# Fused attention stage of a macaron block: q, k and z transposes in the misc banks, the gate product first in a step, GpSimd alone subtracting the row maximum

## The chip, the cores and the metric

The kernel runs on one core of a Trainium2 chip (trn2). The metric is device time in microseconds (us) of the whole launch. Engines are named as in the profile: PE is TensorE, PEld its weight loads, DVE is VectorE, ACT is ScalarE, POOL is GpSimd, SP is SyncE, which issues the DMAs.

## The reference

```python
x = x + 0.5 * ffn(layernorm(x))       # x: 4096 tokens of 256 numbers, fp32
x = x + attention(layernorm(x))
x = x + 0.5 * ffn(layernorm(x))       # the same weights again

def attention(x):                     # groups of 64 tokens, 16 heads of 16
    q, k, v = split(x @ w_qkv)
    q, k = rmsnorm(q, ln_w), rmsnorm(k, ln_w)
    att = softmax(causal(q @ k.T / sqrt(16)))
    return (att @ v) @ w_proj

def ffn(x):                           # 8 routed experts, top 2, capacity 640, and a shared expert
    routed = sum over the chosen experts of weight * (silu(x @ rg) * (x @ ru)) @ rd
    shared = silu(x @ sg) * (x @ su) @ sd          # 256 -> 2048 -> 256
    return shared + routed
```

## The kernel before

**Arithmetic.** Every fp32 product is three fp32r products: each operand is split into a rounded high part and the low rest (names that end in h and l: `zh`, `zl`), and high*high, high*low and low*high are summed in PSUM. ACT makes the high part (a cast), DVE the low part (a subtraction).

**Stages.** Each FFN has three phases, `s0` and `s1` (the two halves of the shared expert, 8 blocks of 512 tokens) and `e` between them (16 expert blocks). A block is 8 chunks of 128 inner columns. A chunk is a *gate* product (6 matmuls of 128x512), a silu on ACT, an *up* product (6 matmuls), `h_product` on DVE (their product, `h_s`), `h_high` on ACT, the low part on DVE (`fused_low`), and a *down* product (12 matmuls of 128x256).

**The fused stage.** The last phase of the first FFN (`s1`), the attention and the first two blocks of the second FFN (`s0`) run together in 40 steps, `fused_step(s)`, one function for each engine. A step works two chunks, n and n+1, of one block (so a block is four steps, c = 0, 2, 4, 6 its first chunk). A tile of 128 tokens of the attention goes through a pipeline over five steps (`LAG`): *stats* in step t+4 (layer norm, giving `azn`), *z* in t+5 (qkv product, rms norm of q and k, transposes of q and k, their high and low parts `qkh` and `qkl`), *keys* in t+6 (scores, mask, row maximum, subtraction, exponential in `p_s`), *probs* in t+7 (transposes of the probabilities, `ph` and `pl`, product with the values `vv`, division) and *out* in t+8 (transpose, projection, sum into `x`). So a middle step works at five tiles at once. Within an engine the order is the order of the code; engines meet at semaphores only.

**Banks.** PSUM has four pairs of banks: `gate_up_p`, `out_p` (down), `quad` (all of the attention but one operation) and `misc` (transposes of the probabilities, and the transposes, router and routing products that prepare the second FFN's blocks, in steps from 24 on).

**PE's order before** in a middle step with c not 0: `z_transpose` (waits until `outputs` of DVE has read `quad`), `y_transpose`, gate n, `project`, `qkv`, down n-1, `prob_transposes`, up n, `head_transposes` (q and k), gate n+1, `scores` (waits until DVE has made `qkl` from `quad`), up n+1, `values` (waits for the mask), down n. With c = 0 down n-1 stands ahead of `project`, since the next operation on DVE is `add_shared`, the sum of the finished block.

**DVE** makes the low parts, the sums, the norms, the mask, the maxima, half of the subtraction of the row maximum (`subtracted`, heads 8 to 15; POOL does heads 0 to 7), and `outputs` (two reductions of the value product and a multiplication). **ACT** casts, takes silu and the exponential; these two need different tables, so a step has two ACT_TABLE_LOADs. **q and k through DRAM:** SP writes `qkh` and `qkl` to `heads_d` with eight DMAs, waits until they have landed, and loads `k_t` and `q_t` with two DMAs each (512 KB for q and 512 KB for k), for the scores of the next step.

Of the kernel before, what the change touches and what calls it, by code (L numbers as in the profile page):

```python
# [28 lines left out]
def program(nc, x_in, w_qkv, ln_w, w_proj, router_w, rg, ru, rd, sg, su, sd, out):  # L29
# [24 lines left out]
    VDEEP = 3  # L54
    PARTS = 4
    HALF_HEADS = C // P * 4
# [5 lines left out]
    with ExitStack() as ctx:  # L62
# [9 lines left out]
        def sem(name):  # L72
# [4 lines left out]
        heads_d = dram("heads_d", [2, 2, HALF_HEADS, PARTS, HD, C], F32)  # L77
# [79 lines left out]
        q_t = sb("q_t", [P, NH // 2, 3, GROUP], F32R, att)  # L157
# [17 lines left out]
        ssq = sb("ssq", [P, 2], F32, att)  # L175
        qke = sb("qke", [P, 2], F32, att)
# [20 lines left out]
            aw_in aw_h aw_l av a_zn a_rs a_qke a_qr a_sub0 a_sub1 a_t a_zh a_zl a_qk a_v a_sq a_qn a_s  # L197
# [99 lines left out]
        HALF = 8  # L297
# [42 lines left out]
        def _(pe):  # L340
# [147 lines left out]
            def z_transpose(t):  # L488
                pe.wait_ge(sm["a_zn"], t + 1)
                wait(pe, sm["a_qn"], t)  # L490
                wait(pe, sm["a_masked"], t - 1)
                for k in range(KC):
                    last = pe.transpose(quad[:, 0, k * P:(k + 1) * P], azn[:, k * P:(k + 1) * P], ident[:, :])
                last.then_inc(sm["a_t"], 1)
# [12 lines left out]
            def qkv(t, out):  # L507
                pe.wait_ge(sm["a_zl"], t + 1)
                wait(pe, sm["a_vl"], t)
                for dst, c0, c1, done in ((quad[:, 0, :], 0, 2 * C, "a_qk"), (quad[:, 1, 0:C], 2 * C, 3 * C, "a_v")):  # L510
# [5 lines left out]
            def head_transposes(t):  # L516
                pe.wait_ge(sm["a_qn"], t + 1)
                for j in range(2):
# [5 lines left out]
            def prob_transposes(t):  # L524
                pe.wait_ge(sm["a_exp"], t + 1)
                wait(pe, sm["a_pl"], t)
                for j in range(NH // 2):
# [4 lines left out]
            def scores(t, z, out):  # L532
                pe.wait_ge(q_in[t % 2], 32 * (t // 2 + 1))
                pe.wait_ge(k_in[t % 2], 32 * (t // 2 + 1))
                if z is not None:
                    pe.wait_ge(sm["a_qkl"], z + 1)
                    pe.wait_ge(sm["a_vl"], z + 1)
                if out is not None:
                    pe.wait_ge(sm["a_o"], out + 1)
                for j in range(NH // 2):  # L540
                    o = (j % 4) * P
                    for g, rows in ((1, P), (0, GROUP + 2)):
                        own = slice(GROUP * g, GROUP * g + GROUP)
                        last = pe.matmul(quad[0:rows, j // 4, o:o + P].rearrange("p (r c) -> p r c", r=2),  # L544
                                         q_t[:, j, g:g + 2, :].rearrange("p a c -> p (a c)")[:, 0:rows],
# [16 lines left out]

            def fused_step(s):
                f, phase, b, c = fused_chunk(s)
                z, keys, probs, out = (tile_at(s, stage) for stage in ("z", "keys", "probs", "out"))
# [3 lines left out]
                uses = [u for (uf, *key), u in use.items() if uf == 1 and key[0] in "TRM" and key[1] != "e"  # L569
                        and (STEPS_OF[1][key[-1]]["M" if key[0] == "M" else key[0]] < (pb, c))]  # L570
                if c == 0:
                    ready(f, phase, b)
                last_tiles, early_down = z is None, z is None or out is None or c == 0
# [12 lines left out]
                if out is not None:  # L586
# [3 lines left out]
                if early_down:  # L590
                    up(n, b % 2, c, buf, SB)
                else:
                    down_of(*chunk_before(f, phase, b, c))
                if probs is not None:
                    if uses:
                        pe.wait_ge(sm["misc_free"], max(uses) + 1)
# [11 lines left out]
                if any(block_at(pf, step, pb, c) is not None for step in ("T", "R", "M")):  # L608
                    wait(pe, sm["a_pl"], probs + 1 if probs is not None else upto(s, -LAG["probs"]))
                    prep(pf, pb, c)  # L610
# [7 lines left out]
                prep(pf, pb, c + 1)  # L618

            def fused():  # L620
                for s in range(FSTEPS):
                    if s == LAG["z"]:
# [46 lines left out]
        def _(act):  # L669
# [83 lines left out]
            def heads_high(t):  # L753
# [3 lines left out]
                nc.scalar.copy(qkh[:, :, :], quad[:, 0, :].rearrange("p (j c) -> p j c", j=2)).then_inc(sm["a_qkh"], 1)  # L757
# [11 lines left out]
            def fused_step(s):  # L769
                f, phase, b, c = fused_chunk(s)  # L770
                z, keys, probs, out = (tile_at(s, stage) for stage in ("z", "keys", "probs", "out"))
# [7 lines left out]
                if z is not None:  # L779
                    act.wait_ge(sm["a_t"], z + 1)  # L780
                    wait(act, sm["a_v"], z)
# [974 lines left out]
```

## Time and profile before

| | |
|---|---|
| time of the launch, median of 3 runs | 2177.05 us (2170.78 to 2178.43) |
| profiled execution, its own time | 2165.33 us |
| its span in the trace | 2163.6 us |
| PE busy | 2092.3 us (97%) |
| DVE busy | 1407.0 us (65%) |
| ACT, POOL busy | 954.3 us (44%), 400.5 us (19%) |
| granted PE clock | 0.998 |

A busy share is that of the whole span. Matmuls are pipelined, with modelled ends, so PE counts as busy somewhat longer than its work holds the next one up: what PE loses is read from the starts of its operations and from its waits. The 30 steps whose scores start from 727.4 us to 1286.1 us are the middle of the fused stage.

### The profile page before, as it was taken

The numbers are of one execution on the slowest core, as the hardware profiler recorded it, in microseconds if no ns is written. First come the engines' busy times: TensorE is split into PE (matmuls) and PEld (weight loads), VectorE is DVE, ScalarE is ACT, GpSimd is POOL, SyncE is SP. The second block draws the span as 40 slices with busy tenths as digits, with TensorE's granted clock in tenths as the row PEclk, the third lists the DMA queues.
The fourth block names the chain that finished last, engine by engine and source line by source line (L and its number), as shares of the span: only waits on it lengthen the run. The fifth ranks groups of instructions, "written<-read, shape, count | busy, mean of one in ns | idle before, by whom it ended". The sixth has DMA issues, their size and how long they took to land.

```text
span 2163.6 us, 37774 instructions
## 1 busy us (share of the span) xinstructions
PE 2092.3 (97%) x13844; PEld 1908.5 (88%) x13844; DVE 1407.0 (65%) x3140; ACT 954.3 (44%) x1878; POOL 400.5 (19%) x370
## 2 busy tenths in 40 slices
PE   8999999999999899999989899999999999999999
PEld 7888899999998777777777778888999999988888
DVE  7666556666664788888888887666466666633333
ACT  3333335545553555555555543333355555532222
POOL 3423211211121111111113222332112121200000
PEclk9999999999999999999999999999999999999999
DMA  9322125554454545554555552322244444441010
GB/s 276 108 98 82 49 82 130 146 135 97 106 121 152 148 107 136 130 131 111 137 132 146 135 129 63 122 65 74 68 99 107 112 104 102 112 135 57 32 59 20
DMA packets 329767, 235.48 MB, mean 109 GB/s; under 512 B 86649, under 2 KB 310317, under 8 KB 329584
## 3 DMA queue, kind: packets, MB, share of 16 engines
q1 hardware_dynamic: 311920, 211.70, 34.7%
q0 software_dynamic: 17664, 21.38, 5.6%
q8 instruction: 110, 1.80, 0.4%
q14 instruction: 73, 0.60, 0.1%
HBM read 137.87 MB, written 101.62 MB: 111 GB/s over the span
## 4 chain that ended last, share of the span: by engine, by line
PE 83%; DVE 9%; issue 4%; SPq 1%; DMA 1%; ACT 1%; POOL 0%; DVEq 0%; ACTq 0%
PE gate_up_p L345 28%; PE quad L345 24%; PE out_p L383 20%; PE misc L383 4%; PE quad L544 2%; DVE p_s L1170 2%; DVE y_s L1179 2%; DVE smax L1166 2%; PE misc L528 1%; PE misc L409 1%; PE quad L521 1%; PE misc L401 1%; PE misc L420 1%; PE misc L418 1%; DVE y_s L1184 1%
## 5 line engine op out<-in xcount | busy, mean ns | idle before, releaser
L345 PE MATMUL gate_up_p<-zh,w 128*128 128x512 f32 (+2 forms) x2368 | 710.9, 362 | 0.6 <-DVE zl L1331 0.5
L718 ACT CAST hh<-h_s 128x512 fp32r<-128x512 f32 (+2 forms) x511 | 276.1, 540 | 721.6 <-DVE h_s L1027 713.1
L345 PE MATMUL quad<-zh,w 128*128 128x512 f32 (+2 forms) x1728 | 482.0, 346 | 0.0
L345 PEld LDWEIGHTS gate_up_p<-zh,w 128*128 128x128 f32 x2368 | 429.9, 189 | 48.1 <-DVE zl L1331 0.9
L383 PE MATMUL out_p<-w,hh 128*128 128x256 f32 x2808 | 455.9, 281 | 0.8 <-DVE hl L1043 0.4
L345 PE MATMUL gate_up_p<-zl,w 128*128 128x512 f32 (+2 forms) x1184 | 422.0, 356 | 0.0
L383 PEld LDWEIGHTS out_p<-w,hh 128*128 128x128 f32 x2808 | 401.9, 189 | 19.6 <-DVE hl L1043 1.6
L1027 DVE TENSOR_TENSOR h_s<-gate_up_p,sg_s 128x512 f32<-128x512 f32 (+2 forms) x296 | 178.6, 603 | 252.3 <-PE gate_up_p L345 238.0
L1043 DVE TENSOR_TENSOR hl<-h_s,hh 128x512 fp32r<-128x512 f32 (+2 forms) x431 | 247.2, 573 | 135.9 <-ACT hh L718 120.6
L345 PEld LDWEIGHTS quad<-zh,w 128*128 128x128 f32 x1728 | 308.7, 188 | 24.5
L345 PE MATMUL quad<-zl,w 128*128 128x512 f32 (+2 forms) x864 | 295.6, 342 | 0.0
L1027 DVE TENSOR_TENSOR h_s<-quad,sg_s 128x512 f32<-128x512 f32 (+2 forms) x215 | 122.8, 571 | 198.8 <-PE quad L345 174.0
L1468 POOL DMA_INDIRECT y_d<-eo,tmeta x80 | 128.7, 1609 | 616.1 <-DVE eo L926 601.4
L345 PEld LDWEIGHTS gate_up_p<-zl,w 128*128 128x128 f32 x1184 | 223.8, 189 | 19.1
L707 ACT ACTIVATE sg_s<-gate_up_p 128x512 f32<-128x512 f32 (+2 forms) x296 | 156.3, 528 | 174.2 <-PE gate_up_p L345 172.6
L383 PE MATMUL out_p<-w,hl 128*128 128x256 f32 x1404 | 224.9, 279 | 0.0
L383 PEld LDWEIGHTS out_p<-w,hl 128*128 128x128 f32 x1404 | 192.3, 189 | 0.0
L345 PEld LDWEIGHTS quad<-zl,w 128*128 128x128 f32 x864 | 162.8, 188 | 11.4
L1445 POOL DMA_INDIRECT slots_d<-zn,slot_i x128 | 128.1, 1001 | 188.7 <-DVE zn L1020 145.5
L707 ACT ACTIVATE sg_s<-quad 128x512 f32<-128x512 f32 (+2 forms) x216 | 108.5, 502 | 116.3 <-PE quad L345 115.6
L701 ACT CAST w<-stage 128x384 fp32r<-128x384 f32 x256 | 131.0, 512 | 21.9 <-DMA stage<-in_L_ffn_rd 20.3
L949 DVE TENSOR_TENSOR w<-stage,w 128x384 fp32r<-128x384 f32 x256 | 140.5, 549 | 0.0
(188 smaller groups left out, 2483.5 us busy)
## 6 DMA issues: line engine op xcount, KB each, us to landing
stage<-in_L_ffn_rg SPq DMA_DIRECT2D x128, 128.0 KB, 2.7
stage<-in_L_ffn_ru SPq DMA_DIRECT2D x128, 128.0 KB, 2.8
stage<-in_L_ffn_rd SPq DMA_DIRECT2D x128, 128.0 KB, 3.0
heads_d<-qkh SPq DMA_DIRECT2D x128, 128.0 KB
heads_d<-qkl SPq DMA_DIRECT2D x128, 128.0 KB
k_t<-heads_d SPq DMA_DIRECT2D x64, 256.0 KB, 3.9
q_t<-heads_d SPq DMA_DIRECT2D x64, 256.0 KB, 4.8
slots_d<-empty SPq DMA_DIRECT2D x16, 662.5 KB, 6.7
```

The costliest lines, as they stand in the source:

```text
L345: last = pe.matmul(dst, a, b, start=(k == 0), stop=(k == 3 * n - 1))
L383: last = pe.matmul(out[:, j // 2, o:o + C], a[:, par, cols], w[:, hi, :], start=(c == 0 and i == 0 and j % 2 == 0), stop=(c == NCH - 1 and ...
L544: last = pe.matmul(quad[0:rows, j // 4, o:o + P].rearrange("p (r c) -> p r c", r=2), q_t[:, j, g:g + 2, :].rearrange("p a c -> p (a c)")[: ...
L701: nc.scalar.copy(W[buf_of(f, u)][:, 0, j, o:o + HALF_PIECE], stage[:, j % 2, o:o + HALF_PIECE]).then_inc(sm["wh_done" if o else "wh_half"], 1)
L707: nc.scalar.activation(sg_s[:, n % 2, 0:ncol], gate_p[bank_of(n)][:, 0:ncol], ACT.Silu).then_inc(sm["silu_done"], 1)
L718: nc.scalar.copy(hh[:, n % 2, 0:ncol], h_s[:, n % 2, 0:ncol]).then_inc(sm["hh_done"], 1)
L949: last = v.tensor_tensor(w[:, 1, j, cols], stage[:, j % 2, cols], w[:, 0, j, cols], ALU.subtract)
L1027: v.tensor_tensor(h_s[:, n % 2, 0:ncol], up_p[bank_of(n)][:, 0:ncol], sg_s[:, n % 2, 0:ncol], ALU.mult).then_inc(sm["h_done"], 1)
L1043: v.tensor_tensor(hl[:, n % 2, 0:ncol], h_s[:, n % 2, 0:ncol], hh[:, n % 2, 0:ncol], ALU.subtract).then_inc(sm["hl_done"], 1)
L1166: v.tensor_reduce(smax[:, :], p_s[:, :, :], AX, ALU.max).then_inc(sm["a_max"], 1)
L1445: g.indirect_dma_start(out=slots_d[f], out_offset=bass.IndirectOffsetOnAxis(ap=slot_i[:, c, t:t + 1], axis=0), in_=zn[:, k % 2, j, :], in_ ...
L1468: g.indirect_dma_start(out=y_d[f], out_offset=bass.IndirectOffsetOnAxis(ap=tmeta[:, q, j:j + 1], axis=0), in_=eo[:, par, j, :], in_offset= ...
```

## The change

- *q and k transposes:* `head_transposes` writes `misc` bank 0 instead of `quad` bank 0; `qkh` and `qkl` read there. `scores` then waits for `a_qn` (DVE has read q and k from `quad`) instead of `a_qkl`. On PE the transposes stand after gate n+1, directly ahead of the scores.
- *z transpose:* it writes `misc` bank 1 and moves from the start of a step to the end of the step before. Its high part on ACT stands behind the exponential, its low part on DVE at the end of that step.
- *The start of a step:* the gate product, then `y_transpose`, then (c = 0: down n-1) `prob_transposes`, which now wait also for the low part of z (`a_zl`), since both use `misc`; then `project`, `qkv`, up n, (c not 0: down n-1), gate n+1, `head_transposes`, `scores`.
- *Row maximum:* `subtracted` is gone from DVE; POOL subtracts all 16 heads in one instruction, and the exponential waits for one semaphore.
- *Exponential's table:* a 1-column exponential of a constant into `spare` stands ahead of the wait.
- *q's load:* one DMA for `q_t`, ahead of k's two, in a new layout with a zero column block after each head pair.
- *DVE's order:* `row_sums`, `inverse_sums` and `pl` stand ahead of `h_product(n)`; `fused_low(n)` ahead of `heads_low` and the mask.

```diff
@@ tensor engine
             def head_transposes(t, uses):
                 pe.wait_ge(sm["a_qn"], t + 1)
+                wait(pe, sm["a_pl"], t - 1)
+                wait(pe, sm["a_qkl"], t)
...
-                        last = pe.transpose(quad[:, 0, o:o + P], qk[:, j, k * P:(k + 1) * P], ident[:, :])
+                        last = pe.transpose(misc[:, 0, o:o + P], qk[:, j, k * P:(k + 1) * P], ident[:, :])
...
+            def prob_transposes(t, z, uses):
                 pe.wait_ge(sm["a_exp"], t + 1)
                 wait(pe, sm["a_pl"], t)
+                pe.wait_ge(sm["a_qkl"], z if z is not None else NT)
+                pe.wait_ge(sm["a_zl"], z + 1 if z is not None else NT)
...
             def scores(t, z, out):
-                pe.wait_ge(q_in[t % 2], 32 * (t // 2 + 1))
+                pe.wait_ge(q_in[t % 2], 16 * (t // 2 + 1))
                 pe.wait_ge(k_in[t % 2], 32 * (t // 2 + 1))
                 if z is not None:
-                    pe.wait_ge(sm["a_qkl"], z + 1)
+                    pe.wait_ge(sm["a_qn"], z + 1)
                     pe.wait_ge(sm["a_vl"], z + 1)
...
-                if z is not None:
-                    if out is not None:
-                        pe.wait_ge(sm["a_ysum"], out + 1)
-                    z_transpose(z)
-                if out is not None and not last_tiles:
-                    y_transpose(out)
                 loaded(f, phase, b, c)
                 gate(n, b % 2, c, buf, SB)
-                if out is not None and last_tiles:
+                if out is not None:
                     y_transpose(out)
                 if early_down:
                     down_of(*chunk_before(f, phase, b, c))
+                if probs is not None:
+                    prob_transposes(probs, z, uses)
                 if out is not None:
                     project(out)
                 if z is not None:
                     qkv(z, out)
-                if early_down:
-                    up(n, b % 2, c, buf, SB)
-                else:
+                up(n, b % 2, c, buf, SB)
+                if not early_down:
                     down_of(*chunk_before(f, phase, b, c))
-                if probs is not None:
...
-                    prob_transposes(probs)
-                if not early_down:
-                    up(n, b % 2, c, buf, SB)
-                if z is not None:
-                    head_transposes(z)
                 loaded(f, phase, b, c + 1)
                 gate(n + 1, b % 2, c + 1, buf, SB)
+                if z is not None:
+                    head_transposes(z, uses)
                 if keys is not None:
                     scores(keys, z, out)
...
                 down_of(f, phase, b, c)
...
+                if ahead is not None:
+                    z_transpose(ahead, uses_by(pf, pb, c + 1))
@@ scalar engine
                 h_high(n + 1, SB)
                 if keys is not None:
-                    act.wait_ge(sm["a_sub0"], keys + 1)
-                    act.wait_ge(sm["a_sub1"], keys + 1)
+                    nc.scalar.activation(spare[:, :], mhalf[:, 0:1], ACT.Exp)
+                    act.wait_ge(sm["a_sub"], keys + 1)
                     nc.scalar.activation(p_s[:, :, :], p_s[:, :, :], ACT.Exp, scale=float(HD) ** -0.5).then_inc(sm["a_exp"], 1)
+                if ahead is not None:
+                    act.wait_ge(sm["a_t"], ahead + 1)
+                    wait(act, sm["a_v"], ahead)
+                    nc.scalar.copy(azh[:, :, :], chunks(misc[:, 1, 0:C])).then_inc(sm["a_zh"], 1)
@@ vector engine
-            def subtracted(t):
...
+                if probs is not None:
+                    inverse_sums(probs)
...
+                    dve.wait_ge(sm["a_ph"], probs + 1)
+                    v.tensor_tensor(pl[:, :, :], pairs, ph[:, :, :], ALU.subtract).then_inc(sm["a_pl"], 1)
                 if z is not None:
...
+                h_product(n, SB)
+                if z is not None:
                     qk_normal(z)
                     values_low(z)
...
+                others(s - 1, 1)
+                fused_low(n)
                 if z is not None:
                     heads_low(z)
...
                     masked(keys)
-                fused_low(n)
-                if keys is not None:
                     highest(keys)
                 h_product(n + 1, SB)
-                if keys is not None:
-                    subtracted(keys)
                 banks(s)
                 if probs is not None:
                     outputs(probs)
                 fused_low(n + 1)
+                if ahead is not None:
+                    dve.wait_ge(sm["a_zh"], ahead + 1)
+                    v.tensor_tensor(azl[:, :, :], chunks(misc[:, 1, 0:C]), azh[:, :, :], ALU.subtract).then_inc(sm["a_zl"], 1)
@@ gpsimd
-                    g.tensor_tensor(p_s[:, 0:HALF, :], p_s[:, 0:HALF, :],
-                                    smax[:, 0:HALF].unsqueeze(2).broadcast_to([P, HALF, GROUP]), ALU.subtract).then_inc(sm["a_sub0"], 1)
+                    g.tensor_tensor(p_s[:, :, :], p_s[:, :, :],
+                                    smax[:, :].unsqueeze(2).broadcast_to([P, NH, GROUP]), ALU.subtract).then_inc(sm["a_sub"], 1)
@@ sync
+                sp.dma_start(q_t[:, :, 0, :].rearrange("p (x m) t -> p x m t", x=2 * KC).bitcast(F32),
+                             rows[0].rearrange("(m p) (x t) -> p x m t", p=P, t=GROUP)).then_inc(q_in[par], 16)
...
-                for g in range(2):
-                    mine = rows[0].rearrange("(m p) (c g t) -> g p c m t", p=P, c=KC, g=2)[g]
-                    sp.dma_start(q_t[:, :, 2 * g, :].rearrange("p (c m) t -> p c m t", c=KC).bitcast(F32),
-                                 mine).then_inc(q_in[par], 16)
```

PE before, where a middle step begins (c not 0): the end of down n, then z transpose, y transpose, the gate product, and the first rows of the projection.

```order
L383 MATMUL out_p<-w,hh 128x256 x4
L493 MATMUL quad<-ident,azn 128x128 x2
L499 MATMUL quad<-ident,y_s 128x128 x2
L345 MATMUL gate_up_p<-zh,w 128x512
L345 MATMUL gate_up_p<-zl,w 128x512
L345 MATMUL gate_up_p<-zh,w 128x512 x2
L345 MATMUL gate_up_p<-zl,w 128x512
L345 MATMUL gate_up_p<-zh,w 128x512
L345 MATMUL quad<-aw,yh 128x256 x2
```

PE in the changed kernel, the same place.

```order
L383 MATMUL out_p<-w,hh 128x256 x4
L494 MATMUL misc<-ident,azn 128x128 x2
L345 MATMUL gate_up_p<-zh,w 128x512
L345 MATMUL gate_up_p<-zl,w 128x512
L345 MATMUL gate_up_p<-zh,w 128x512 x2
L345 MATMUL gate_up_p<-zl,w 128x512
L345 MATMUL gate_up_p<-zh,w 128x512
L500 MATMUL quad<-ident,y_s 128x128 x2
L541 MATMUL misc<-ident,p_s 128x128 x8
L345 MATMUL quad<-aw,yh 128x256 x2
```

The z transpose is now that of the next step's tile, the gate product stands ahead of the y transpose, and the transposes of the probabilities have come forward to stand ahead of the projection.

ACT before, from the last cast of a step to the second silu of the next (hh is the cast of h, L807 the exponential, yh and azh the high parts of y and z, sg_s silu, L789 the squares of q and k).

```order
L718 CAST hh<-h_s 128x512
L807 ACT_TABLE_LOAD
L807 ACTIVATE p_s<-p_s 128x1024
L778 CAST yh<-quad 128x256
L782 CAST azh<-quad 128x256
L707 ACT_TABLE_LOAD
L707 ACTIVATE sg_s<-gate_up_p 128x512
L789 ACTIVATE qk,ssq<-quad 128x256 x2
L766 CAST vv<-quad 64x8x16 x4
L795 CAST ph<-misc 128x1024
L757 CAST qkh<-quad 128x512
```

ACT in the changed kernel, the same place.

```order
L728 CAST hh<-h_s 128x512
L811 ACT_TABLE_LOAD
L811 ACTIVATE spare<-mhalf 128x1
L813 ACTIVATE p_s<-p_s 128x1024
L817 CAST azh<-misc 128x256
L788 CAST yh<-quad 128x256
L717 ACT_TABLE_LOAD
L717 ACTIVATE sg_s<-gate_up_p 128x512
L793 CAST ph<-misc 128x1024
L799 ACTIVATE qk,ssq<-quad 128x256 x2
L776 CAST vv<-quad 64x8x16 x4
```

The table load now belongs to the 1-column exponential, which waits for nothing of the attention; the cast of z follows the exponential, ahead of that of y; the cast of the probabilities stands ahead of the squares.

## Rows read from the trace of the kernel before

**Rows 1.** The page, busy time by engine: us, share of the span, instructions.

```profile
PE 2092.3 (97%) x13844; PEld 1908.5 (88%) x13844; DVE 1407.0 (65%) x3140; ACT 954.3 (44%) x1878; POOL 400.5 (19%) x370
```

**Rows 2.** Busy time by stretch: 19 and 10 steps, one with c=4, one into c=0.

```profile
core 0: us, PE busy (x) PEld busy (x) DVE busy (x) ACT busy (x) POOL busy (x), PEclk, DMA share, GB/s
727.40:1084.30 356.90, 325.67 (x2166) 277.23 (x2166) 292.92 (x542) 187.63 (x362) 43.48 (x57) 1.00 0.50 127
1084.30:1286.10 201.80, 179.16 (x1191) 152.57 (x1191) 171.62 (x379) 107.49 (x201) 53.60 (x50) 0.99 0.53 136
783.85:802.40 18.55, 17.12 (x115) 14.61 (x115) 15.09 (x29) 9.87 (x20) 2.29 (x3) 1.00 0.46 114
802.40:821.60 19.20, 17.13 (x114) 14.48 (x115) 15.96 (x30) 9.91 (x20) 2.29 (x3) 1.00 0.61 166
```

**Rows 3.** Waits of PE's loads, those 19 steps: us in total, times, longest.

```profile
PEld quad L493 <- DVE y_s L1179: 17.9, 14, 1.3
PEld quad L544 <- issue: 13.2, 19, 1.0
```

**Rows 4.** The timeline, first half of a step: start us, us, engine, operation, idle before.

```profile
783.82 1.56 PE L544 MATMUL quad<-k_t,q_t 128*128 128x128 f32 x16 [0.18 <-issue]
...
785.22 0.44 PE L345 MATMUL gate_up_p<-zh,w 128*128 128x512 f32 x1
785.42 1.22 DVE L1160 TENSOR_TENSOR p_s<-quad,causal 128x1024 f32<-128x1024 f32 x1 [0.68 <-PE quad L544]
...
787.16 1.21 DVE L1166 TENSOR_REDUCE smax<-p_s 128x16 f32<-128x1024 f32 x1
...
788.45 1.05 POOL L1421 TENSOR_TENSOR p_s<-p_s,smax 128x512 f32<-128x512 f32 x1 [9.16 <-DVE smax L1166]
...
788.68 0.72 PE L383 MATMUL out_p<-w,hh 128*128 128x256 f32 x4
788.88 1.16 DVE L1170 TENSOR_TENSOR p_s<-p_s,smax 128x512 f32<-128x512 f32 x1
789.00 0.62 ACT L718 CAST hh<-h_s 128x512 fp32r<-128x512 f32 x1 [4.73 <-DVE h_s L1027]
...
790.12 1.28 ACT L807 ACT_TABLE_LOAD   x1 [0.49 <-DVE p_s L1170]
...
791.40 0.20 PEld L493 LDWEIGHTS quad<-ident,azn 128*128 128x128 f32 x2 [1.29 <-DVE y_s L1179]
...
791.41 1.06 ACT L807 ACTIVATE p_s<-p_s 128x1024 f32<-128x1024 f32 x1
...
792.67 0.38 ACT L782 CAST azh<-quad 128x256 fp32r<-128x256 f32 x1
...
793.59 0.40 PE L345 MATMUL quad<-aw,yh 128*128 128x256 f32 x2
```

**Rows 5.** The timeline, second half of the same step.

```profile
798.75 0.48 PE L345 MATMUL gate_up_p<-zh,w 128*128 128x512 f32 x1
...
800.22 0.60 PE L521 MATMUL quad<-ident,qk 128*128 128x128 f32 x4
...
800.58 0.48 PE L345 MATMUL gate_up_p<-zh,w 128*128 128x512 f32 x1
...
802.09 1.21 DVE L1260 TENSOR_TENSOR pl<-misc,ph 128x1024 fp32r<-128x1024 f32 x1
```

**Rows 6.** The timeline of DVE in a step with c = 0.

```profile
963.65 1.23 DVE L916 SCALAR_TENSOR_TENSOR x<-out_p,x 128x1024 f32<-128x1024 f32 x1 [0.49 <-PE out_p L383]
...
968.81 1.18 DVE L1139 TENSOR_TENSOR vv<-quad,vv 64x128 fp32r<-64x128 f32 x4
```

**Rows 7.** POOL's widest subtraction, by form: busy us, mean ns.

```profile
L1407 POOL TENSOR_TENSOR w<-stage,w 128x768 fp32r<-128x768 f32 x8 | 16.6, 2081 | 6.2 <-ACT w L695 6.2
```

**Rows 8.** Heads through DRAM: cast of q and k, issue of q's loads, time to landing.

```profile
782.29 0.59 ACT L757 CAST qkh<-quad 128x512 fp32r<-128x512 f32 x1 [0.81 <-PE quad L521]
...
792.51 1.36 SPq L1595 DMA_DIRECT2D q_t<-heads_d  x2
...
DMA to landing us min/median/max: 4.3/4.8/6.2
```

More of the change, by code:

```diff
@@ L509, in qkv @@
                 wait(pe, sm["a_vl"], t)
+                wait(pe, sm["a_qn"], t)
+                wait(pe, sm["a_masked"], t - 1)
+                if out is not None:
+                    pe.wait_ge(sm["a_ysum"], out + 1)
                 for dst, c0, c1, done in ((quad[:, 0, :], 0, 2 * C, "a_qk"), (quad[:, 1, 0:C], 2 * C, 3 * C, "a_v")):
@@ L539, in scores @@
                     pe.wait_ge(sm["a_o"], out + 1)
+                queries = q_t[:, :, :, :].rearrange("p i a c -> p (i a c)")
                 for j in range(NH // 2):
@@ L561, in values, with uses_by @@
                 last.then_inc(sm["a_y"], 1)
+            def uses_by(f, b, c):
+                return [u for (uf, *key), u in use.items() if uf == f and key[0] in "TRM" and key[1] != "e"
+                        and STEPS_OF[f][key[-1]][key[0]] < (b, c)]
             def fused_step(s):
                 f, phase, b, c = fused_chunk(s)
-                z, keys, probs, out = (tile_at(s, stage) for stage in ("z", "keys", "probs", "out"))
+                z, keys, probs, out, ahead = (tile_at(s, stage) for stage in ("z", "keys", "probs", "out", "stats"))
                 buf = buf_of(f, unit_of(phase, b))
@@ L617, in fused_step @@
                 down_of(f, phase, b, c)
-                prep(pf, pb, c + 1)
+                assert all(block_at(pf, step, pb, c + 1) is None for step in ("T", "R", "M"))
+                if ahead is not None:
+                    z_transpose(ahead, uses_by(pf, pb, c + 1))
             def fused():
                 for s in range(FSTEPS):
-                    if s == LAG["z"]:
+                    if s == LAG["stats"]:
                         pe.wait_ge(sm["aw_l"], 1)
@@ L770, in fused_step @@
                 f, phase, b, c = fused_chunk(s)
-                z, keys, probs, out = (tile_at(s, stage) for stage in ("z", "keys", "probs", "out"))
+                z, keys, probs, out, ahead = (tile_at(s, stage) for stage in ("z", "keys", "probs", "out", "stats"))
                 n = chunk(f, phase, b, c)
@@ L778, in fused_step @@
                     nc.scalar.copy(yh[:, :, :], chunks(quad[:, 1, 0:C])).then_inc(sm["a_yh"], 1)
-                if z is not None:
-                    act.wait_ge(sm["a_t"], z + 1)
-                    wait(act, sm["a_v"], z)
-                    nc.scalar.copy(azh[:, :, :], chunks(quad[:, 0, 0:C])).then_inc(sm["a_zh"], 1)
                 silu(n, SB)
+                if probs is not None:
+                    act.wait_ge(sm["a_pt"], probs + 1)
+                    wait(act, sm["a_y"], probs)
+                    nc.scalar.copy(ph[:, :, :], pairs).then_inc(sm["a_ph"], 1)
                 if z is not None:
@@ L1153, in heads_low @@
                     dve.wait_ge(qkl_sv[(t - 1) % 2], 64 * ((t - 1) // 2 + 1))
-                v.tensor_tensor(qkl[:, :, :], quad[:, 0, :].rearrange("p (j c) -> p j c", j=2), qkh[:, :, :],
+                v.tensor_tensor(qkl[:, :, :], misc[:, 0, :].rearrange("p (j c) -> p j c", j=2), qkh[:, :, :],
                                 ALU.subtract).then_inc(sm["a_qkl"], 1)
@@ L1208, in fused_step @@
                 n = chunk(f, phase, b, c)
-                draining = z is None and out is not None
                 if out is not None:
@@ L1214, in fused_step @@
                     stats(ahead)
-                if z is not None:
-                    dve.wait_ge(sm["a_zh"], z + 1)
-                    v.tensor_tensor(azl[:, :, :], chunks(quad[:, 0, 0:C]), azh[:, :, :], ALU.subtract).then_inc(sm["a_zl"], 1)
                 if s == 0:
@@ L1220, in fused_step @@
                 others(s - 1, 0)
-                if probs is not None and c == 0:
-                    row_sums(probs)
                 prev = before(phase, b) if phase == "s1" or b else ("s1", NB - 1)
@@ L1233, in fused_step @@
                     v.tensor_tensor(xtile(out), quad[:, 1, C:2 * C], xtile(out), ALU.add).then_inc(sm["a_o"], 1)
-                if probs is not None and c and not draining:
+                if probs is not None:
                     row_sums(probs)
@@ L1237, in fused_step @@
                     stats(ahead)
-                if probs is not None and c and draining:
-                    row_sums(probs)
-                if z is None and out is None:
-                    h_product(n, SB)
+                if probs is not None:
+                    inverse_sums(probs)
                 if ahead is not None and c == 0:
```

69 lines of the change are left out of this document (28 added, 41 removed).

## The prediction

> **What bounds the kernel now.** I read the page first: PE is busy for 97% of the span [rows 1], so time can only come from places where PE waits, or from work taken off it, and the change takes no matmul away. It touches the fused stage alone. There I cut the trace at the start of the scores, once a step, and read busy time by stretch: a step takes 18.55 us, or 19.20 when the step that ends it begins a block (c = 0), and DVE is busy for 15.1 to 16.0 of it [rows 2]. Neither engine is full: two engines work in turns. The list of waits says where. Over 19 steps the loads of the z transpose, the first thing of a step, waited 17.9 us for DVE's `outputs` (another part of that wait stands under "issue"), and those of the scores 13.2 us [rows 3]. The second is put down to "issue", but by the code the scores wait for `qkl`, which DVE makes in `quad`. In the timeline of one step the first wait is 1.29 us: DVE's half of the subtraction (788.88, 1.16 us) stands ahead of `outputs`, and `outputs` ahead of the z transpose [rows 4]. So a step has about 1.3 + 0.7 us of waits that depend on the order, and some 0.3 for the mask ahead of `values`, which the change leaves.
>
> **The change, for a step with c not 0.** I set the clock to 0 at the start of up n+1, just behind the scores (785.22 in rows 4), and follow each engine with the durations of before.
>
> The chain through the attention: mask at 0.20, 1.22 us; the maximum follows it at once, now that `fused_low` stands elsewhere: 1.46 to 2.67. POOL starts 0.08 later, as before (788.45 against 788.37) [rows 4]. Its whole subtraction, 128x1024, is not in the trace. Bounds: twice the 1.05 us of 128x512, 2.1; or the rate of its 128x768 subtraction, 2.08 x 4/3 = 2.8 [rows 4, 7]. I take 2.1, since the half is the same operation on the same tile; end 4.85. Meanwhile ACT: the cast of h started 1.84 after the maximum (789.00 against 787.16), so now at 3.30, until 3.92; then the table load, 1.28, until 5.2. The 1-column exponential is bounded by nothing and by the 0.38 us of a 256-column cast; I take 0.2. So the exponential starts at 5.4, not at 4.93, when POOL allows it, and ends at 6.46 (1.06 us). At 2.8 us POOL would end at 5.5 and cost 0.2 more. Then the cast of z, 0.38, and its low part on DVE, about the same: the transposes of the probabilities, which now wait for that low part, may start at 7.3 [rows 4].
>
> PE: its down product ended at 790.11 (791.40 less 1.29), thus 4.9. Then the z transpose, 0.2 (half of the 0.36 of the four q and k transposes, 800.22 to 800.58), the gate product, 1.47 (as the up product, 798.75 to 800.22), the y transpose, 0.2 [rows 4, 5]. PE stands at the transposes of the probabilities at 6.75 and waits 0.55. Behind that wait stand the projection, qkv and everything else on PE, so it counts in full. It is the new wait; the 1.3 at the start of the step goes, because `outputs` is not needed before the y transpose, and the gate product covers it. From 7.3: before, projection, qkv, down, probability transposes and up followed each other without a gap from 793.59 to 800.22, 6.63; gate 1.47, q and k transposes 0.36, scores 1.40 (783.82 to 785.22) [rows 4, 5]. Sum 9.86, step 17.2 us. The scores no longer wait for `qkl`; their other condition, the low part of v, I find on DVE 0.3 us before PE needs it. Gain 18.55 - 17.2 = 1.35.
>
> The edits that cost nothing: the removed half subtraction (DVE had it between the maximum and `outputs`; now `outputs` comes early, and the gate covers the rest), and the wait of the q and k transposes for `pl` (gate n+1 and down cover it).
>
> **A step with c = 0.** Here the down product stands ahead of the probability transposes and hides the 0.55. But DVE is late: `add_shared` can start at 4.9 + 0.2 + 1.47 + 0.2 + 1.4 (the down product, 788.68 to 790.11) and a hand-over, 8.3. From its start to the end of the low part of v DVE took 963.65 to 969.99, 6.34 us, before [rows 6]. The new order puts `row_sums` (a reduction as the maximum's, 1.21) and `pl` (1.21) into this stretch; with the overlap of 0.08 that neighbours show, 2.26 more [rows 4, 5]. Low part of v at 16.9, scores behind it, 1.4 and hand-overs: 18.5. Gain 19.20 - 18.5 = 0.7.
>
> **Sum.** The 19 clean steps hold 14 of the first kind and 5 of the second (14 x 18.55 + 5 x 19.20 = 355.7 of 356.9): 14 x 1.35 + 5 x 0.7 = 22.4. The next 10 steps take 20.2 us each, with the second FFN's preparation on DVE (17.2 us busy a step), POOL's scatters and weight parts [rows 2]. The waits that the change removes are there too, but DVE has less room in the new order, where nearly all its work lies on the loop. Bounds 0 and 10 x 1.18, the mean gain; I take 8. The steps before 727 and after 1286 us have part of the work: 0 to 4, I take 3. Together 33. The profiled execution took 2165.33, its span 2163.6, so 2132 by its time; the median of the runs is 11.7 above it, and I forecast 2144 for a median.
>
> **A rule against it.** The trace shows a table load of 1.28 us, with the exponential 0.01 us behind it (790.12 + 1.28, 791.41) [rows 4]. The Trainium skill, page "ScalarE: Activation LUTs", section "What ACT_TABLE_LOAD costs", says that each switch costs, beside a load of about 1283 ns, a drain of about 1380 ns. By that the exponential would start at about 6.8 (an estimate from that page), the step would be 18.6, and next to nothing would be won with c not 0. The load agrees; no drain shows in this trace, and the sum goes by the row.
>
> **The rivals.**
> *The table load is not hidden:* if the 1-column exponential does not bring the load forward, or something else stands between load and exponential, the exponential starts 4.93 + 1.28 = 6.2, 0.8 later, all of it on PE's path. Then 14 x 0.55 + 5 x 0.7 = 11.2, with 4 and 2 for the rest 17: 2160. For it: the chain has ten hand-overs, and each can cost more than I took. Against it: the order on ACT shows load and small exponential ahead of the exponential.
> *A gap behind the load:* if ACT stood still behind the early load for as long as the load takes, 1.28, the exponential would start at 6.7, the step would be 18.5, and 14 x 0.05 + 5 x 0.7 with 2 for the rest make 6: 2171. Before, the gap was 0.01 [rows 4].
> *More than forecast:* if POOL, ACT and DVE are quicker and the 0.55 goes, the step is 16.6; 14 x 1.95 + 5 x 0.7 = 31, with 12 and 4 for the rest 47: 2130.
> *Slower, by the way of q and k through DRAM:* the scores of the next step need the loads. Before, `qkh` was ready at 782.88, the second load of q was issued at 793.19 and landed 4.8 later (up to 6.2): 15.1 (16.5) after the cast, against scores at 19.5 [rows 8, 2]. In a step of 17.2, with the cast 0.9 behind the start of the scores, they come at 16.3: the slack shrinks from 4.4 to 1.2. q's load is now one DMA of 512 KB. Same bytes and one issue less: 14.4 to 15.1, and nothing happens. If it takes twice the 4.8 and k's loads queue behind it: 19.9, a step of 20.8; (20.8 - 18.55) x 14 + (20.8 - 19.2) x 5 = 40 over 19 steps, 61 over 29: 2238. It decides from 17.7 on, where a step takes 18.6 again. Against it: the two loads of before went to the same tile, one behind the other, with the same bytes.
> *No change at all* needs the gain of the clean steps and a loss in the ten crowded ones of the same size.
>
> **How the numbers follow.** Forecast (2132 to 2156) 0.60; more than that (around 2130 and below) 0.12; load not hidden (2156 to 2166) 0.11; the gap behind the load 0.02; no net gain from losses in the crowded steps 0.06; slower by DRAM 0.09. A measurement of this kernel tells about 0.5%, 10.9 us. Faster by more, below 2166: 0.60 + 0.12 and a little over half of the 0.11, 0.78; within: the rest of the 0.11, the 0.02 and the 0.06, 0.13; slower 0.09. The range 2122 to 2168 leaves out the slower case, the gap, and the far ends of the others.
>
> **What will show it.** Right: the transposes of the probabilities wait for DVE's `azl` with c not 0, about 0.5 us a step; no wait of the z transpose; scores without a wait except with c = 0, where they wait for the low part of v; steps of 17.2 and 18.5; POOL's subtraction 2.0 to 2.2 us. Wrong: scores that wait for `q_t` or `k_t`; an exponential that starts more than 6 us behind up n+1; steps of the crowded stretch that are no shorter.

## The result, and the profile after

The median fell from 2172.84 us (9 runs, 2169.91 to 2186.59) to 2161.25 us (9 runs, 2155.23 to 2167.70); over all of these runs the ratio is 0.9942, with a 95% interval of [0.9922, 0.9963]. By the medians that is a gain of 11.6 us, where 33 were forecast. The profiled executions differ by less, 2165.33 and 2164.44 us: the code ahead of and behind the fused stage, which is the same in both, ran 4.1 and 3.2 us longer in the one after. So what follows counts by stretch of the stage. The granted clock was 0.985 in the profiled execution of after (0.998 before) and 0.983 to 0.988 over its nine runs; in 23 more runs of the kernel before, made beside the experiments, it was 0.990 to 0.998.

The page of after, busy time by engine, and below it the granted PE clock in 40 slices:

```profile
PE 2107.2 (97%) x13844; PEld 1931.2 (89%) x13844; DVE 1381.9 (64%) x3108; ACT 958.6 (44%) x1910; POOL 425.2 (20%) x370
...
PEclk9999999999999999999899999999999999999999
```

PE is busy for 14.9 us more than in [rows 1], with as many instructions. Work that is the same and takes longer is the first hint; the page's clock row shows it in one digit only. The busy time by stretch, columns as in [rows 2], shows it plainly: the first steps of the stage, the same 19 and 10 steps as in [rows 2], then one step, and 13.7 us out of that step.

```profile
685.50:735.80 50.30, 42.59 (x234) 35.70 (x233) 28.16 (x62) 20.98 (x49) 6.25 (x8) 0.93 0.35 87
735.80:1078.90 343.10, 326.01 (x2167) 285.62 (x2167) 277.53 (x521) 189.62 (x381) 59.95 (x57) 0.97 0.52 133
1078.90:1282.20 203.30, 188.37 (x1190) 163.93 (x1190) 165.68 (x370) 109.27 (x211) 59.44 (x49) 0.92 0.53 135
1038.40:1061.40 23.00, 22.91 (x114) 20.49 (x114) 14.31 (x28) 9.35 (x20) 3.15 (x3) 0.70 0.38 92
1038.50:1052.20 13.70, 13.70 (x57) 12.69 (x58) 7.06 (x10) 3.42 (x5) 1.91 (x1) 0.50 0.49 128
```

The 19 clean steps gained 13.8 us (22.4 forecast), the ten crowded ones lost 1.5 (gain of 8 forecast), and the first steps lost 4.3: their row of before reads

```profile
681.40:727.40 46.00, 41.30 (x234) 34.23 (x233) 28.54 (x63) 20.45 (x48) 5.36 (x8) 0.96 0.38 96
```

In the last row of after the clock is 0.50: PE ran at 1.2 GHz instead of 2.4. Such stretches, each at 0.50, add up to 61.4 us from 717 to 1319 us, in nine places of 3.4 to 13.7 us; before there were three of 3.4, 10.2 us in all. Where PE sets the pace, such a stretch costs up to half of its length, so up to 31 us against 5.

**A step at the full clock** is close to the forecast. The timeline of after in a step with c not 0; it answers to [rows 4]:

```profile
791.26 0.45 PE L345 MATMUL gate_up_p<-zh,w 128*128 128x512 f32 x1
...
794.01 1.91 POOL L1413 TENSOR_TENSOR p_s<-p_s,smax 128x1024 f32<-128x1024 f32 x1 [6.44 <-DVE smax L1176]
...
794.57 0.62 ACT L728 CAST hh<-h_s 128x512 fp32r<-128x512 f32 x1 [3.92 <-DVE h_s L1037]
...
795.20 1.28 ACT L811 ACT_TABLE_LOAD   x1
...
796.50 0.20 ACT L811 ACTIVATE spare<-mhalf 128x1 f32<-128x1 f32 x1
796.61 1.04 ACT L813 ACTIVATE p_s<-p_s 128x1024 f32<-128x1024 f32 x1
...
797.94 0.42 DVE L1266 TENSOR_TENSOR azl<-misc,azh 128x256 fp32r<-128x256 f32 x1 [0.50 <-ACT azh L817]
...
798.51 0.74 PE L541 MATMUL misc<-ident,p_s 128*128 128x128 f32 x5 [0.35 <-DVE azl L1266]
```

From the start of up n+1 the exponential starts at 5.35 us (5.4 forecast) and the transposes of the probabilities at 7.25 (7.3), behind a wait of 0.35 on `azl` (0.55). Undisturbed steps with c not 0 took 16.94 to 17.0 us (17.2), those into c = 0 18.95 (18.5).

**Where the clock fell.** PE's timeline of after around the opening of a step with c = 0:

```profile
1035.26 0.40 PE L345 MATMUL gate_up_p<-zh,w 128*128 128x512 f32 x1
1037.14 0.66 PE L530 MATMUL misc<-ident,qk 128*128 128x128 f32 x4 [1.48 <-DVE qk L1156]
1038.44 2.81 PE L559 MATMUL quad<-k_t,q_t 128*128 128x128 f32 x16 [0.65 <-DVE vv L1149]
1041.05 0.74 PE L345 MATMUL gate_up_p<-zh,w 128*128 128x512 f32 x1
```

PE waits 1.48 us for `qk`, transposes q and k, waits 0.65 for the low part of v, and from 1038.5 on everything takes twice as long: 2.81 us for the 16 score matmuls (1.57 at 789.85), and the step takes 23.0. The waits of PE in the 19 clean steps, first before, then after (us in total, times, longest):

```profile
PE quad L493 <- DVE y_s L1179: 15.2, 14, 1.1
PE quad L493 <- issue: 5.6, 5, 1.3
PE quad L544 <- issue: 4.9, 18, 0.5
PE quad L521 <- DVE qk L1146: 1.5, 5, 0.4
```

```profile
PE misc L530 <- DVE qk L1156: 7.4, 5, 1.5
PE misc L541 <- DVE azl L1266: 3.6, 11, 0.4
PE quad L559 <- DVE vv L1149: 3.1, 5, 0.6
PE quad L559 <- DMA k_t<-heads_d: 2.0, 4, 0.6
```

Before, PE waited 27 us, about the same in every step. After, it waits 16 us, but 10.5 of them lie in five places, the openings of the steps with c = 0. Of the other eight half-clock stretches four began at such openings too (755.2, 826.9, 1117.0, 1198.9), one in the wait of 5.24 us for `k_t` ahead of the first scores (717.6), and two 2.3 to 2.4 us behind a wait of 1.03 ahead of the router's narrow products in the crowded steps (1157.9, 1243.3); the last (1315.0) answers to one of before (1320.1).

### The profile page after: what moved, and what is told of

Its sections match the earlier page's. It is cut to its first block, busy times and chain, and to the rows that moved or that the text cites. A ratio compares the mean times of both kernels' runs of the same rounds, so it can differ in the third digit from the quotient of the medians.

```text
span 2162.7 us, 37790 instructions
## 1 busy us (share of the span) xinstructions
PE 2107.2 (97%) x13844; PEld 1931.2 (89%) x13844; DVE 1381.9 (64%) x3108; ACT 958.6 (44%) x1910; POOL 425.2 (20%) x370
## 4 chain that ended last, share of the span: by engine, by line
PE 85%; DVE 5%; issue 3%; DMA 3%; SPq 2%; ACT 2%; another core or an unknown queue 0%; POOL 0%; DVEq 0%; ACTq 0%; POOLq 0%
PE gate_up_p L345 28%; PE quad L345 24%; PE out_p L383 21%; PE misc L383 4%; PE quad L559 2%; PE quad L574 1%; DMA k_t<-heads_d 1%; PE misc L541 1%; PE misc L409 1%; DMA heads_d<-qkl 1%; SPq L1571 1%; DVE h_s L1037 1%; PE quad L575 1%; PE misc L401 1%; DVE p_s L1170 1%
## 5 line engine op out<-in xcount | busy, mean ns | idle before, releaser
L345 PEld LDWEIGHTS gate_up_p<-zh,w 128*128 128x128 f32 x2368 | 435.0, 191 | 51.2 <-DVE h_s L1037 1.7
```

Source lines behind the costliest of these rows:

```text
L345: last = pe.matmul(dst, a, b, start=(k == 0), stop=(k == 3 * n - 1))
```

## The experiments

The theory: the steps gain what was forecast, and the clock, which falls where PE now waits longest, takes much of that back. The rivals: the way of q and k through DRAM became late, the whole subtraction on POOL holds DVE up, or the table load is not what the change needs. The matmuls added in e1, e2, e7 and e8 have results that nothing reads; what these kernels compute is the same. Each ratio is to runs of the kernel before made beside the experiment: their median is 2172.59 us for e1 to e4 and 2179.01 us for e5 to e8, so the two groups are compared by ratio and not by time.

**e1_fill_c0.** Seven extra matmuls stand in the wait ahead of the transposes of q and k, three in that ahead of the scores, with c = 0 only.

```diff
+            def filler(dst, z, n):
+                for _ in range(n):
+                    pe.matmul(dst, ones[:, :], zh[:, z, 0, :], start=True, stop=True)
...
+                if z is not None and c == 0:
+                    out_free(f, phase, b)
+                    filler(out_p[:, 1, :], b % 2, 7)
                 if z is not None:
                     head_transposes(z, uses)
+                if z is not None and c == 0:
+                    filler(out_p[:, 1, :], b % 2, 3)
```

> The changed kernel with ten extra matmuls (ones by zh, 128x512, into the free bank of out_p; nothing reads their result) on PE in each step with c = 0: seven in the wait ahead of the q and k transposes (1.65 us), three in the wait ahead of the scores (0.81 us). Clock theory: the changed kernel loses half of every stretch in which the granted clock is at half (nine stretches, 61 us, in the fused stage, against three, 10 us, before), and they begin just behind waits of PE; the five that follow the waits of c = 0 (3.4, 3.4, 13.7, 3.4 and 6.8 us) go, the kernel gets 15 us faster: ratio to before 0.987. Loop theory: the gain was lost to longer steps (DMA round trip, DVE), the clock costs nothing of it; work in a wait changes nothing or adds a little: 0.994 to 0.997.

Measured: 2152.67 us, 0.9897 [0.9868, 0.9926], where 0.987 was expected by the clock theory; the interval holds that and just touches after's. The clean and the crowded steps of e1:

```profile
734.30:1068.30 334.00, 326.73 (x2216) 286.04 (x2217) 277.68 (x521) 189.64 (x381) 59.86 (x57) 1.00 0.53 136
1068.30:1266.30 198.00, 187.77 (x1220) 164.53 (x1221) 166.80 (x371) 108.67 (x211) 60.25 (x50) 0.96 0.55 139
```

The clock of the clean steps is 1.00 and they take 334.0 us, 22.9 less than before. The steps into c = 0 still take 18.95: the waits are as long, only PE does something in them. The half clock that is left lies in the first steps, at the end of the stage and in those crowded steps that hold or follow the router's products, where nothing was added; none is left at an opening with c = 0.

**e2_fill_all.** As e1, with 22 such matmuls ahead of the first scores and 5 ahead of the router's products.

```diff
+                if s == LAG["keys"]:
+                    filler(misc[:, 1, :], b % 2, 22)
                 if keys is not None:
                     scores(keys, z, out)
...
+                    if c == 4 and keys is not None:
+                        filler(misc[:, 1, :], b % 2, 5)
                     wait(pe, sm["a_qkl"], upto(s, 1 - LAG["z"]))
```

> As the kernel with extra matmuls in the steps with c = 0, and besides 22 of them (into bank 1 of misc) in the wait for the heads in the first step with scores (5.4 us), and five in the wait ahead of each router product (1.15 us). Clock theory: all or nearly all half-clock stretches of the fused stage go, 27 to 30 us faster than the changed kernel: ratio to before 0.980 to 0.983, steps of 17.0 and 18.9 us throughout the first 19. Loop theory: 0.994 to 0.997.

Measured: 2144.77 us, 0.9862 [0.9837, 0.9888], clear of after's interval. The first, the clean and the crowded steps of e2:

```profile
684.40:732.90 48.50, 45.04 (x256) 37.10 (x256) 28.40 (x62) 20.98 (x49) 6.24 (x8) 1.00 0.37 92
732.90:1067.20 334.30, 326.86 (x2217) 285.83 (x2217) 276.98 (x519) 188.99 (x380) 59.96 (x57) 1.00 0.53 136
1067.20:1261.40 194.20, 185.19 (x1232) 161.66 (x1231) 167.76 (x373) 109.18 (x212) 60.24 (x50) 0.98 0.56 142
```

Against [rows 2] the clean steps gain 22.6 us and the crowded ones 7.6; the forecast had 22.4 and 8. In part that agreement is luck: at the full clock steps with c not 0 take 17.0 us where 17.2 were forecast, those into c = 0 take 18.95 for 18.5, and over 14 and 5 steps the two errors, 2.8 and 2.3 us, nearly cancel. Against after, the three stretches give back 1.8 + 8.8 + 9.1 = 19.7 us; the profiled executions differ by 19.9 and the medians by 16.5. The clock theory had expected more, 27 to 30 us (0.980 to 0.983): half the length of a half-clock stretch is the most that it can cost, and not what each costs. The same opening as above, PE's timeline in e2:

```profile
1030.07 0.39 PE L345 MATMUL gate_up_p<-zh,w 128*128 128x512 f32 x1
1030.30 1.77 PE L584 MATMUL out_p<-zh,ones 128*128 128x512 f32 x7
1031.95 0.66 PE L530 MATMUL misc<-ident,qk 128*128 128x128 f32 x4
1032.36 0.94 PE L584 MATMUL out_p<-zh,ones 128*128 128x512 f32 x3
1033.25 1.57 PE L559 MATMUL quad<-k_t,q_t 128*128 128x128 f32 x16
```

The scores take 1.57 us again.

**e3_sums_early.** No extra matmul; the order of DVE is mended instead. With c = 0 `row_sums` goes ahead of `add_shared`, where DVE waits for the down product.

```diff
                 others(s - 1, 0)
+                if probs is not None and c == 0:
+                    row_sums(probs)
...
-                if probs is not None:
+                if probs is not None and c:
                     row_sums(probs)
```

> The changed kernel with row_sums of a step with c = 0 back ahead of add_shared on DVE, where it stood before the change. Both theories: the 18.95 us of the interval into a step with c = 0 falls by about 0.7, eight times, 5 to 6 us. Loop theory: that is all, ratio 0.991 to 0.992. Clock theory: the wait ahead of the q and k transposes is also shorter (1.65 to about 0.9), and if some of the half-clock stretches behind it go, up to 15 us more: 0.985 to 0.990.

Measured: 2148.23 us, 0.9869 [0.9842, 0.9896]. The clean and the crowded steps of e3, and PE's waits in the clean ones:

```profile
733.80:1063.20 329.40, 316.31 (x2166) 276.99 (x2166) 276.68 (x520) 189.00 (x380) 59.86 (x57) 1.00 0.55 138
1063.20:1261.20 198.00, 183.51 (x1191) 160.07 (x1190) 165.38 (x371) 109.70 (x212) 59.31 (x49) 0.95 0.54 139
```

```profile
PE quad L559 <- DVE vv L1149: 3.2, 5, 0.7
...
PE misc L530 <- DVE qk L1156: 1.8, 5, 0.4
```

The wait for `qk` shrinks from 1.5 to 0.4 us, the steps into c = 0 from 18.95 to 17.85, and the clock of the clean steps is 1.00 with no extra work on PE. The step gained more than the 0.7 us expected. So it is the wait that matters, and not something that the extra matmuls bring along.

**e4_two_loads.** q's load is two DMAs again, q_in counting 32 instead of 16 (the scores' slice of q_t follows the other layout).

```diff
-                sp.dma_start(q_t[:, :, 0, :].rearrange("p (x m) t -> p x m t", x=2 * KC).bitcast(F32),
-                             rows[0].rearrange("(m p) (x t) -> p x m t", p=P, t=GROUP)).then_inc(q_in[par], 16)
+                for g in range(2):
+                    mine = rows[0].rearrange("(m p) (c g t) -> g p c m t", p=P, c=KC, g=2)[g]
+                    sp.dma_start(q_t[:, 8 * g:8 * g + 8, 0, :].rearrange("p (c m) t -> p c m t", c=KC).bitcast(F32),
+                                 mine).then_inc(q_in[par], 16)
```

> The changed kernel with q loaded by two DMAs of 256 KB again (a layout of q_t that allows it), still ahead of the two of k. Loop theory with the DMA round trip as the limit: the issue of the first load of k (1.2 to 2.0 us now, 0.63 before) is short again, the last landing comes about 0.6 earlier (16.2 to 15.6 us behind the cast of q and k), the steps that hang on it get 0.2 to 0.5 shorter: 3 to 6 us, ratio 0.991 to 0.993. Clock theory: within 0.1% of the changed kernel, 0.994.

Measured: 2158.05 us, 0.9908 [0.9881, 0.9936], which overlaps with after's. The issues of k's loads (ns, least, median, longest) and the time to landing in the clean steps, in before, after and e4:

```profile
L1591 SPq DMA_DIRECT2D k_t<-heads_d x38: 617/626/642, 734.7 to 1073.9; - x38
...
DMA to landing us min/median/max: 3.3/4.0/5.1
```

```profile
L1585 SPq DMA_DIRECT2D k_t<-heads_d x38: 626/1232/2032, 744.8 to 1073.7; - x38
...
DMA to landing us min/median/max: 5.0/5.7/7.9
```

```profile
L1587 SPq DMA_DIRECT2D k_t<-heads_d x38: 639/682/1998, 744.0 to 1070.2; - x38
...
DMA to landing us min/median/max: 4.5/4.9/7.6
```

One load of 512 KB does make the issues behind it longer, and two loads undo most of that. But the last landing behind the cast of q and k, worked out over all steps from cast, issues and landings, was at a median of 15.6 us before, 16.2 after and 16.0 here, where 15.6 was expected. As a price of the change this is small. The time does not settle its size: 0.9908 lies by what the rival had expected (0.991 to 0.993), and the interval holds the 0.994 of the clock theory too.

**e5_half_on_dve.** POOL subtracts from heads 0 to 7, DVE from the rest behind `h_product(n + 1)`, as before the change, and the exponential waits for both halves; the rest of the change stays.

```diff
+                    v.tensor_tensor(p_s[:, 8:NH, :], p_s[:, 8:NH, :],
+                                    smax[:, 8:NH].unsqueeze(2).broadcast_to([P, NH - 8, GROUP]), ALU.subtract).then_inc(sm["a_sub1"], 1)
...
-                    g.tensor_tensor(p_s[:, :, :], p_s[:, :, :],
-                                    smax[:, :].unsqueeze(2).broadcast_to([P, NH, GROUP]), ALU.subtract).then_inc(sm["a_sub"], 1)
+                    g.tensor_tensor(p_s[:, 0:8, :], p_s[:, 0:8, :],
+                                    smax[:, 0:8].unsqueeze(2).broadcast_to([P, 8, GROUP]), ALU.subtract).then_inc(sm["a_sub"], 1)
```

> The changed kernel with the subtraction of the row maximum divided as before (POOL heads 0 to 7, DVE heads 8 to 15, between h_product and outputs). By the sum of the prediction the 1.16 us on DVE is covered by the gate product: the probability transposes wait as before for the table load and the chain behind it, steps with c not 0 stay at 17.0 to 17.2 us, the time within 0.3% of the changed kernel (ratio to before 0.992 to 0.997). The other view: DVE is on the loop, and each step is 0.5 to 1.1 us longer: 15 to 35 us slower, ratio 1.001 to 1.010.

Measured: 2163.76 us, 0.9926 [0.9901, 0.9952], no different from after. Steps took 17.0 to 17.1 us with c not 0 and 19.15 into c = 0. Who subtracts is worth 0.2 us in one step of four: behind the gate product DVE has the time with c not 0. So the gain does not come from relieving DVE of its half; the order and the banks are left as its source, and of these no edit was tried alone.

**e6_no_spare.** The 1-column exponential is left out.

```diff
-                    nc.scalar.activation(spare[:, :], mhalf[:, 0:1], ACT.Exp)
                     act.wait_ge(sm["a_sub"], keys + 1)
```

> The changed kernel without the 1-column exponential. If that instruction is what brings the table load forward, the load stands behind the wait again, the exponential starts 0.8 us later and the probability transposes wait 0.8 longer in 22 steps: 12 to 18 us slower, ratio 1.000 to 1.002. If the single semaphore is enough (the load of before carried the wait for the second one), nothing changes or 0.1 us a step is won: 0.992 to 0.995.

Measured: 2158.98 us, 0.9918 [0.9889, 0.9948], steps of 16.94 to 17.0 as in after. The timeline of e6, POOL's subtraction and ACT behind it:

```profile
791.03 1.90 POOL L1412 TENSOR_TENSOR p_s<-p_s,smax 128x1024 f32<-128x1024 f32 x1 [6.43 <-DVE smax L1175]
791.58 0.62 ACT L728 CAST hh<-h_s 128x512 fp32r<-128x512 f32 x1 [3.99 <-DVE h_s L1036]
792.22 1.28 ACT L812 ACT_TABLE_LOAD   x1
793.51 1.06 ACT L812 ACTIVATE p_s<-p_s 128x1024 f32<-128x1024 f32 x1
```

The load starts behind the cast of h without it too, 0.7 us before POOL's subtraction ends (791.03 + 1.90), while in [rows 4] it waited 0.49 for DVE's half. By the code the exponential now waits for POOL alone; before, it had two halves to wait for, and the load stood behind one of them. That the number of waits decides where the load stands was not tried alone; that the small exponential is not what hides the load is shown.

**e7_all_fill_sums and e8_all_two_loads.** e7 is e3 with the extra matmuls of e2 (three and three with c = 0); e8 is e7 with e4's loads.

> row_sums early in steps with c = 0, and the extra matmuls (three and three with c = 0, 22 in the first step with scores, five ahead of each router product). Clock theory: the two gains add, less the part of the second that was the clock's: 17.0 and 17.9 us a step with no half-clock stretch in the first 19, 2135 to 2140 us, ratio 0.982 to 0.985. If early sums already held the clock by themselves in the clean steps: the same, with 3 to 8 us under the kernel with early sums from the wait for the heads and the router products. Loop theory: not under the kernel with early sums, 0.987.

> As the kernel with early sums and extra matmuls, and q loaded by two DMAs. The last landing of the loads was 16.0 us behind the cast of q and k with two loads and 16.2 with one, so by the medians this wins 0.2 us in the steps that hang on it: 0 to 3 us under the kernel with one load, not to be told from none. If the long landings are fewer with two loads, up to 5 us.

Measured: e7 2141.99 us, 0.9828 [0.9800, 0.9857]; e8 2141.35 us, 0.9823 [0.9797, 0.9850]. These are the fastest versions here, by the ratios some 25 us below after; the two cannot be told apart, nor clearly from e2. The clean steps of e7 took 330.1 us (329.4 in e3): fillers add nothing where early sums already shorten the wait. In the ten crowded ones, in the one trace of each, they did (192.9 us, 198.0 in e3).

**All traces together.** After, e4, e5 and e6 leave the waits at the openings of the five clean steps with c = 0 as they are, 1.47 to 1.49 and 0.64 to 0.80 us. At 14 of these 20 openings a stretch at half clock begins within 1.3 us of the start of the scores. In e1, e2, e7 and e8 the waits are filled, in e3 the first is 0.35 to 0.38 us; at none of these 25 openings does one begin. This is what ties the clock to these waits.

## Why the prediction came out as it did

**The step that failed is the sum.** "14 x 1.35 + 5 x 0.7 = 22.4", then 8 and 3, price every step at the full clock, which the row of before shows (1.00) [rows 2], and a wait at its length alone. That the change draws the waits together was in the working (18.5 us with c = 0, because "DVE is late"), but not what PE's clock does there: the cost of running at half clock behind the gathered waits stands at nothing in the sum. The runs put that cost at 19.7 us in the profiled executions and 16.5 between the medians of after and e2. By the medians 33 - 11.6 = 21 us were missed; in the profiled executions the stage gained 8.2 us (13.8 - 1.5 - 4.3 + 0.2), so 25 were. Either way the clock is about four fifths of it; most of the rest lies in the ends.

**The step with c not 0** (17.2; measured 17.0) is right, and by its own chain. The subtraction on POOL took 1.906 us, below the lower bound of 2.1. In four of the clean steps the scores waited for k (2.0 us in all, in the list of waits above); the prediction had named that as a sign of being wrong and priced it at nothing.

**The step with c = 0** (18.5; measured 18.95) is right in kind and 0.45 too short. `add_shared` started 8.4 us behind up n+1 (8.3 forecast), but the stretch from there to the end of the low part of v took 8.95 us (1029.23 to 1038.18) and not 6.34 + 2.26 = 8.6:

```profile
1029.23 1.23 DVE L926 SCALAR_TENSOR_TENSOR x<-out_p,x 128x1024 f32<-128x1024 f32 x1 [0.56 <-PE out_p L383]
...
1035.30 0.69 DVE L1037 TENSOR_TENSOR h_s<-gate_up_p,sg_s 128x512 f32<-128x512 f32 x1
...
1037.00 1.18 DVE L1149 TENSOR_TENSOR vv<-quad,vv 64x128 fp32r<-64x128 f32 x4
```

The new order puts `h_product(n)`, 0.69 us, into this stretch too, and the sum left it out; shorter waits of DVE made up for part of it. e3 shows that `row_sums`, half of the 2.26, need not stand there.

**The ten crowded steps** (8, bounds 0 and 11.8; measured -1.5 in after, 7.6 in e2) were sized right for the full clock. That they were no shorter was named as a sign of being wrong, and it showed; its cause is the clock, and not the want of room on DVE that the prediction feared. **The ends** (3, bounds 0 and 4; measured -4.3 at the front and 0.2 at the end) were wrong in sign. The wait of PE's loads ahead of the first scores grew from 2.5 to 5.4 us; it is a wait for heads from DRAM in both. Of the 4.3, the fillers of e2 give back 1.8; 2.5 stay, about as much as that wait grew. Why it grew was not tried.

**The way through DRAM** was forecast at 14.4 to 15.1 us behind the cast; it took 16.2. Before, over all steps, it had been 15.6; the 15.1 was read from one step. It did not decide, which the prediction put at 17.7, but it used the slack up: in undisturbed steps with c not 0 the scores come 16.1 to 17.0 us behind the cast, so much less than 17 us a step is not to be had as long as the heads take this way.

**The rivals.** "Load not hidden" gives 2160, close to the time measured, but its mark is absent: the exponential starts at 5.35 us and not at 6.2. The agreement is chance. The gap behind the load did not come: the small exponential starts 0.02 us behind the load (795.20 + 1.28, 796.50). The Trainium skill, page "ScalarE: Activation LUTs", section "What ACT_TABLE_LOAD costs", has a drain of about 1380 ns with each switch; the load's length agrees (1.28), a drain is not seen.

**What stays open.** Which property of a wait brings the clock down. Of five openings with c = 0 and equal waits, two (896.9 and 968.1 us) were followed by no half clock, one by 13.7 us of it; and in the profiled execution before the change, waits of 1.1 to 1.3 us in every step were followed by none in the clean steps. Other runs of that kernel had a granted clock down to 0.990, so it too lost the full clock at times; where is not known, since one execution was traced. The two waits at an opening, and the transposes of q and k between them, were never changed one at a time, other than the first in e3. That filling these waits, or shortening the first, removes it is shown; no more than that. In e2 two stretches of 3.4 us are left in the crowded steps, in e7 others, and their cause was not tried.

## What to carry to other kernels

When a reordering takes many small waits away and leaves a few long ones, the sum of the waits is not the price: read the granted clock of the stretches behind them, and count a stretch at 0.50 for up to half of its length. Shorten such a wait by the order of the engine that is late (e3), and where that cannot be done, give PE work to do in it (e2). Before an engine is relieved of work, ask whether it had time for it in the new order: here it had (e5).

## What the runs showed of the hardware

The clock came down at openings with waits of 1.48 + 0.65 us on PE (3 of 5 in after, 14 of 20 with e4, e5 and e6), and stayed at 1.2 GHz for 3.4 to 13.7 us, although PE was busy the whole time (13.70 of 13.70 us from 1038.5 us on). That step lost 6.0 us over a stretch of 13.7. The Trainium skill, page "TensorE: Matmul & The Clock Gate", section "HAM oscillation — how this bites in real kernels", says that PE loses its full clock again in waits inside a loop and that the price is half of the throttled time; the price agrees (6.0 of at most 6.85), and the page's case is a wait for DMA, while here most were waits for DVE.

The issue of a load of k behind a DMA of 512 KB on SP's queue took 1232 ns at the median (up to 2032); behind two of 256 KB it took 682, and before, where k's loads went ahead of q's, 626.

GpSimd's subtraction of 128x1024 took 1906 ns in each of 32 steps (1899 to 1908), less than the 2081 of the 128x768 one in [rows 7]: the width alone does not give a duration there.
